# A conv-attention hybrid on eight cores: the last dynamic convolutions, the weights' load and the norm ahead of the feed-forward in another order

## The chip, the cores and the metric

The program runs on all eight cores of one Trainium2 chip. Every core gets all eight images (its own first) and all weights, works out every stage that needs statistics over the whole batch, and hands back its own image. The metric is the device time in microseconds of the slowest core; lower is better. The engines are PE (matmuls, transposes), DVE (elementwise work and reductions), ACT (activations and copies), POOL (elementwise work without PSUM) and SP (the queue that issues most transfers).

## The reference

`x` is 8 images of 16 x 16 tokens with 192 channels, float32. In order:

```
x = x + wavelet_gate_conv(group_norm(x))
x = x + attention_with_relative_positions(group_norm(x))      # 12 heads of 16, 256 tokens
t = t + dynamic_conv(layer_norm(t))
t = t + quantised_ffn(layer_norm(t))
t = t + causal_attention(layer_norm(t));  t = t + experts(layer_norm(t))
```

The two that matter here:

```
# dynamic_conv(query), K = 9 taps, 12 heads
dw   = depthwise_conv(query, dw_w)                # 9 taps
pw   = per_head_matmul(dw, pw_w) + pw_b
kern = per_head_matmul(pw * query, ak_w) + ak_b   # 9 logits per token and head
w    = softmax(kern)
v    = query @ pt_w.T + pt_b
out[token] = sum_k w[token, head, k] * v[token + k - 4]

# quantised_ffn(x): statistics over ALL tokens of all images come first
cs  = 2 ** round(log2(sqrt(max|x| per channel) / sqrt(max|w1| per channel)))
xq  = fake_quant(x / cs)                          # needs min and max of everything
h   = gelu(xq @ fake_quant(w1 * cs).T + b1);  out = fake_quant(fake_quant(h) @ fake_quant(w2).T + b2)
```

So nothing of the feed-forward's activations can begin before the last image has its dynamic convolution, its sum and its norm.

## The kernel before

It is written engine by engine: each engine has a program of its own and waits on semaphores, so the order within an engine is fixed by hand. The attention is a loop over 96 steps of (image, head) `i` with a tail up to step 110. Other work is hung into it by tables of steps (`NORM_AT`, `POINT_AT`, `KERN_AT`, `VALUES_AT`, `HALVES_AT`): norm (DVE), its transposes (PE) and copy (ACT), the depthwise taps of images 0 to 4 (ACT multiplies, POOL adds) and their merge on PE (`pointwise`, "mix"), the gate (DVE), and so on.

What is left when the loop ends is done by a list, `SLIDING`, of (name, number). Each engine goes through the whole list (`follow`) and does the items that it has a function for. Their names, which the prediction uses:

- `part`: a third of a convolution of images 5 to 7 (`convolve`), 36 matmuls of 96x256 in PE for each image; `mix`: the same for an earlier image whose taps are merged (`pointwise`)
- `turn`: transposes of a normed image (PE), copy into `qpad` (ACT); `norm`: the norm itself (DVE); `gate`: product with the query (DVE)
- `values`: `v` of an image (PE), copied by ACT into `v_tok`, then stored by SP to `v_rows` and loaded again as windows, 128 tokens x 9 x 192 (864 KB) for each half of an image (`load_windows`, L708); there are four window buffers
- `kernels`, `maxima`, `exponents`, `weights`: logits of two images (PE), their maximum (DVE), exponential (ACT), softmax (DVE)
- `slide n`: half `n` of 16; DVE multiplies the window by the weights (L2266). The nine products must then be summed: of the odd half by POOL (`sum_values`, six additions, L891 to L903), of the even half by a DVE reduction (L2274) where the image's number is below `SUMMED` = 5, and by PE (`sum_window`, nine accumulating matmuls with the identity, L1291, and one for the residual) from image 5 on
- `sum`: that sum on PE, and its copy by ACT; `ranges`, `quantise`: statistics of the feed-forward's weights and the rounding of `w2` (DVE), its transposes (PE)

Behind the list comes the norm ahead of the feed-forward, `ln2f`: the aggregates of 14 tiles and of the last two, then `norm_all` (DVE subtracts and multiplies, L1872; PE transposes, L1061; ACT copies, L1564; DVE takes maximum and minimum, L2323) over the eight images, and from the extremes a chain of small instructions to the scale of the feed-forward's input. SP loads the feed-forward's weights (`load_weights`, L691 to L694) after the last convolution, between the windows 13 and 14.

## Time and profile before

| | us |
|---|---|
| median of 3 runs | 558.94 (557.08 to 568.65) |
| the profiled execution | 559.12 |
| its span, slowest core (3) | 557.4 |
| spans of the eight cores | 546.8 to 557.4 |
| mean granted TensorE clock of the cores | 0.812 to 0.833 |

Shares of the span: PE 76%, PE's weight loads 55%, DVE 70%, ACT 41%, POOL 28%. How to read it: the shares are means over stages with different limits. The attention's scores are done at 266 us and its last head at 297; the feed-forward's first matmul starts at 422; the end of the dynamic convolutions and the norm lie between. In a timeline row the columns are start, duration, engine, source line, operation, destination and sources with their shapes, the count of instructions merged into the row, and in brackets the engine's idle time before it with what ended it.

### The profile page before, as it was taken

The page shows a single profiled execution, that of the slowest core. Times are in us where ns is not written, and L with a number is a line of the kernel's source. Part 1 is how long each engine was busy: PE and PEld are TensorE (multiplying, and loading weights), DVE is VectorE, ACT ScalarE, POOL GpSimd, SP SyncE. Part 2 cuts the span into 40 slices and gives each one's busy share as a digit, 9 for nine tenths or more (in the row PEclk, how much of TensorE's full clock was granted, in tenths as well). Part 3 has the DMA queues.
Part 4 walks back from the last instruction along what each step waited for, and adds up shares of the span by engine and source line. Part 5 has one row for each costly group of instructions (what it writes and reads, how often), then busy time and mean ns, then how long its engine had stood idle before and what let it go on. Part 6 is the DMA issues. An engine that isn't in the chain of part 4 may idle for free.

```text
span 557.4 us, 7343 instructions; the slowest of 8 cores (546.8 to 557.4 us)
## 1 busy us (share of the span) xinstructions
PE 425.9 (76%) x2469; PEld 307.1 (55%) x2469; DVE 390.0 (70%) x866; ACT 228.6 (41%) x469; POOL 154.3 (28%) x191
## 2 busy tenths in 40 slices
PE   3479799989788999899978699936518371775997
PEld 3343437379565766666856577835313070453796
DVE  5899637555776677777395959979877898863432
ACT  3355422152154559866762101000428740652331
POOL 4110114230106002355318643584200253000100
PEclk9659779788688799999967589977659766867799
DMA  5400005746786554320054125690000036500000
GB/s 132 98 2 1 0 0 171 239 127 184 219 239 159 144 143 143 86 62 3 31 185 170 56 91 194 204 281 16 2 0 0 0 108 130 159 0 2 0 3 14
DMA packets 36145, 52.96 MB, mean 95 GB/s; under 512 B 6374, under 2 KB 32060, under 8 KB 35084
## 3 DMA queue, kind: packets, MB, share of 16 engines
q1 hardware_dynamic: 34108, 48.95, 29.9%
q10 hardware_dynamic: 2000, 3.54, 2.1%
q8 instruction: 20, 0.33, 0.2%
q14 instruction: 17, 0.14, 0.1%
HBM read 37.42 MB, written 12.44 MB: 89 GB/s over the span
## 4 chain that ended last, share of the span: by engine, by line
PE 43%; DVE 30%; SPq 8%; DMA 6%; ACT 6%; issue 4%; POOL 2%; ACTq 0%; DVEq 0%; POOLq 0%
PE ps L1181 6%; PE ps L1252 4%; PE ps L1196 4%; PE ps L1492 3%; DVE arena L2407 3%; SPq L597 3%; PE ps L1236 3%; PE ps L1482 3%; DMA arena<-in_L_ffn_b_dram 2%; PE ps L1022 2%; PE ps L992 2%; SPq L585 2%; SPq L609 2%; DVE nmx L1895 2%; DVE arena L2323 2%
## 5 line engine op out<-in xcount | busy, mean ns | idle before, releaser
L1895 DVE TENSOR_REDUCE nmx<-ps 128x2 f32<-128x512 f32 x96 | 63.2, 679 | 30.7 <-PE ps L961 30.2
L1516 ACT ACTIVATE arena<-ps 128x512 f32<-128x512 f32 x96 | 56.1, 589 | 50.6 <-PE ps L979 50.0
L961 PE MATMUL ps<-k_slot,q_slot 112*128 112x256 f32 x192 | 46.8, 335 | 3.5 <-ACT arena L1653 2.2
L979 PE MATMUL ps<-q_slot,k_slot 114*128 114x256 f32 x192 | 45.8, 326 | 3.4 <-DMA q_slot<-nmx_rows 2.5
L961 PEld LDWEIGHTS ps<-k_slot,q_slot 112*128 112x128 f32 x192 | 33.5, 214 | 12.4 <-issue 4.6
L1181 PE MATMUL ps<-arena,wqkv 96*96 96x512 f32 x64 | 37.1, 738 | 2.1 <-ACT arena L1588 2.1
L979 PEld LDWEIGHTS ps<-q_slot,k_slot 114*128 114x128 f32 x192 | 32.7, 210 | 9.1 <-ACT arena L1516 4.9
L870 POOL TENSOR_TENSOR arena<-arena 96x256 f32<-96x256 f32 x30 | 20.7, 725 | 54.0 <-ACT arena L1698 54.0
L2266 DVE TENSOR_TENSOR arena<-arena 128x1728 f32<-128x1728 f32 x16 | 32.9, 2073 | 0.1
L992 PE MATMUL ps<-arena 128*17 128x256 f32 x384 | 27.9, 412 | 0.0
L1698 ACT ACTIVATE arena<-arena,dw_sb 96x256 f32<-96x256 f32 x60 | 26.6, 497 | 0.3 <-POOL arena L877 0.3
L2563 DVE SCALAR_TENSOR_TENSOR res<-ps,arena,res 128x192 f32<-128x192 f32 x32 | 11.9, 413 | 20.1 <-PE ps L1492 20.1
L1196 PE MATMUL ps<-arena,rel_bd 96*96 96x128 f32 x128 | 23.0, 352 | 2.5 <-DVE arena L2148 2.5
L1291 PE MATMUL ps<-arena,ident 128*128 128x192 f32 x54 | 14.4, 443 | 12.7 <-DVE arena L2266 12.7
L1252 PE MATMUL ps<-arena 96*96 96x256 f32 x108 | 24.0, 378 | 0.0
L1181 PEld LDWEIGHTS ps<-arena,wqkv 96*96 96x96 f32 x64 | 12.3, 201 | 21.0 <-issue 20.5
L891 POOL TENSOR_TENSOR arena<-arena 128x768 f32<-128x768 f32 x8 | 14.5, 1808 | 33.3 <-DVE arena L2266 33.1
L1196 PEld LDWEIGHTS ps<-arena,rel_bd 96*96 96x96 f32 x128 | 20.1, 186 | 6.5 <-issue 4.2
L795 POOL TENSOR_TENSOR gsm<-gsm,negh 96x8 f32<-96x8 f32 x4 | 7.0, 1743 | 58.0 <-DVE gsm L2004 58.0
L1564 ACT ACTIVATE arena<-ps 96x512 f32<-96x512 f32 (+1 forms) x10 | 5.8, 591 | 36.9 <-PE ps L1061 28.8
L1291 PEld LDWEIGHTS ps<-arena,ident 128*128 128x128 f32 x54 | 13.3, 271 | 13.5 <-DVE arena L2266 13.5
L1252 PEld LDWEIGHTS ps<-arena 96*96 96x96 f32 x108 | 17.6, 164 | 5.6
(339 smaller groups left out, 1052.3 us busy)
## 6 DMA issues: line engine op xcount, KB each, us to landing
arena<-v_rows SPq DMA_DIRECT2D x16, 864.0 KB, 6.4
q_slot<-scr_q_top SPq DMA_DIRECT2D x12, 192.0 KB, 4.4
k_slot<-scr_k_top SPq DMA_DIRECT2D x12, 192.0 KB, 3.5
arena<-in_L_ffn_w_dram SPq DMA_DIRECT2D x1, 2304.0 KB, 13.2
q_slot<-arena SPq DMA_DIRECT2D x18, 96.0 KB, 3.0
res<-in_x_dram SPq DMA_DIRECT2D x4, 384.0 KB, 6.4
v_rows<-arena SPq DMA_DIRECT2D x8, 192.0 KB, 2.0
arena<-in_L_ffn_w_dram SPq DMA_DIRECT2D x1, 1536.0 KB, 9.9
```

Of the source, the lines that this page charges most:

```text
L870: pool.tensor_tensor(taps[:, kc, n, :], taps[:, kc, n, :], taps[:, kc, half + n, :], ALU.add).then_inc(sp_depth, 1)
L961: last = nc.tensor.matmul(ps[:, SCORE_BANKS[j % 3], st * S:(st + 1) * S], q[0:-2, st * P:(st + 1) * P], k[0:-2, :], start=True, stop=True)
L979: last = nc.tensor.matmul(ps[:, 2 + i % 2, tt * S:(tt + 1) * S], k[:, tt * P:(tt + 1) * P], q[:, :], start=True, stop=True)
L992: last = nc.tensor.matmul(ps[32 * n:32 * n + V1_WIDE, 4, 0:S], values(i // NH, tt, i % NH), probs[:, i % 8, tt * S:(tt + 1) * S], start=tt ...
L1181: last = nc.tensor.matmul(ps[0:CH, bank, :], wqkv[0:CH, k, at:at + CH], xn[0:CH, k, n * BLK:(n + 1) * BLK], start=k == 0, stop=k == KC - 1)
L1196: last = nc.tensor.matmul(o, rel_bd[:, int(what == "rw"), i:i + IMG, :].rearrange("p k n -> p (k n)"), rhs, start=True, stop=True)
L1252: last = nc.tensor.matmul(ps[0:CH, CONV_BANK.get(b, 6), kc * S:(kc + 1) * S], merged_all[:, kc, k, :], qpad[0:CH, kc, b, k:k + S], start=k ...
L1291: nc.tensor.matmul(bank, ident[:, :], windows[2 * b % 4][:, k, :], start=k == 0, stop=False)
L1516: nc.scalar.activation(probs[:, i % 8, :], ps[:, 2 + i % 2, :], ACT.Exp).then_inc(a.p_ready, 1)
L1698: last = nc.scalar.activation(taps[:, kc, n, :], qpad[0:CH, kc, b, n:n + S], ACT.Identity, scale=dw_sb[:, kc, n:n + 1])
L1895: vec.tensor_reduce(mine, ps[:, SCORE_BANKS[j % 3], :].rearrange("p (t s) -> p t s", s=S), AX, ALU.max, negate=True).then_inc(a.mx_ready, 1)
L2266: vec.tensor_tensor(by_head, by_head, kern[:, half, :, :].rearrange("p h k -> p k h").unsqueeze(3).to_broadcast([P, KW, NH, D]), ALU.mult) ...
```

## The change

- `SLIDING` is written out by hand in a new order, with new names: `second` (POOL's sum of an odd half), `finish` (one image's statistics on DVE, its power and shift on POOL), `final_norm`, `final`, `extremes` (the norm `ln2f` of one image: by ACT, transposed by PE and copied by ACT, extremes by DVE), `range` (weights' statistics, apart for `w2` and `w1`) and `round` (rounding of `w2`, on ACT instead of DVE).
- `SUMMED` goes from 5 to 3: the even halves of images 3 and 4 are summed on PE too. From image 4 on (`SWAPPED`) the odd half is loaded and weighed before the even one.
- The hook tables change: norm 5 and 6, turn 5, gate 3, mix 4, halves 2 and 3 and a third of convolution 5 have other steps. Convolutions and mix 4 use banks 7 and 4 instead of 6 and 0, `ln2f` uses banks 6 and 7.
- The weights' load stands behind window 5 and no longer waits for the last convolution; some of the feed-forward's tiles lie elsewhere in the arena.

Diff, its core:

```diff
-        NORM_AT, TAPS_AT, POINT_AT = 42, 45, 64
+        TAPS_AT = 45
+        NORM_AT, TURN_AT = (42, 54, 66, 78, 90, 98, 104), (43, 55, 67, 79, 91, 101)
+        POINT_AT, GATE_AT = (64, 76, 88, 100, 103), (65, 77, 89, 101)
+        PART_AT = (107,)
         TAP_ADDS = KC * SPREAD // 2 + 2 * KC
         LAST_STEP = NB * NH + TAIL
-        KERN_AT = (85, 103)
+        KERN_AT, MAXIMA_AT, EXPONENTS_AT, WEIGHTS_AT = (85, 104), (86, 105), (87, 106), (89, 108)
         VALUES_AT = (84, 87, 92, 98)
-        HALVES_AT = (92, 95, 102, 105)
+        HALVES_AT = (92, 95, 101, 102)
         MERGE_AT = (90,)
         CONV_PARTS = 3
-        CONV_BANK, KERN_BANK = {5: 0, 6: 0}, (0, 0, 1, 0)
-        BESIDE = {4: ([("mix", 4), ("part", (5, 0)), ("values", 4)], [("gate", 4), ("norm", 6)]),
-                  5: ([("turn", 6), ("part", (5, 1)), ("part", (5, 2)), ("values", 5)], [("gate", 5), ("norm", 7)]),
-                  6: ([("turn", 7)], []),
-                  7: ([("kernels", 2), ("part", (6, 0)), ("part", (6, 1)), ("part", (6, 2))], [("maxima", 2), ("weights", 2)]),
-                  8: ([("part", (7, 0)), ("values", 6)], [("gate", 6)]),
-                  9: ([("part", (7, 1)), ("part", (7, 2))], [("gate", 7)]),
-                  10: ([("values", 7)], []),
-                  11: ([("kernels", 3)], [("maxima", 3), ("weights", 3)]),
-                  13: ([], [("ranges", 0)])}
-        SUMMED = 5
-        SLIDING = [("stats", 7)]
+        CONV_BANK, KERN_BANK, VALUES_BANK, FINAL_BANK = {4: 7, 5: 4, 6: 7, 7: 4}, 0, 1, 6
+        SUMMED, SWAPPED = 3, 4
+        SLIDING = [("stats", 7), ("values", 4), ("part", (5, 1)), ("finish", 0), ("slide", 4), ("part", (5, 2)), ("gate", 4), ("turn", 6),
+                   ("values", 5), ("slide", 5), ("part", (6, 0)), ("second", 2), ("norm", 7), ("gate", 5), ("turn", 7), ("finish", 1),
+                   ("part", (6, 1)), ("slide", 6), ("kernels", 2), ("range", 2), ("part", (6, 2)), ("maxima", 2), ("round", 2), ("slide", 7),
+                   ("values", 6), ("exponents", 2), ("weights", 2), ("second", 3), ("part", (7, 0)), ("range", 1), ("gate", 6), ("finish", 2),
+                   ("part", (7, 1)), ("part", (7, 2)), ("slide", 9), ("slide", 8), ("second", 4), ("values", 7), ("sum", 3), ("gate", 7),
+                   ("kernels", 3), ("final_norm", 0), ("final_norm", 1), ("finish", 3), ("sum", 4), ("maxima", 3), ("exponents", 3),
+                   ("weights", 3), ("final", 0), ("slide", 11), ("final", 1), ("slide", 10), ("second", 5), ("final_norm", 2),
+                   ("final_norm", 3), ("finish", 4), ("sum", 5), ("extremes", 0), ("extremes", 1), ("slide", 13), ("final", 2), ("final", 3),
+                   ("slide", 12), ("second", 6), ("final_norm", 4), ("extremes", 2), ("sum", 6), ("extremes", 3), ("finish", 5), ("slide", 15),
+                   ("final", 4), ("slide", 14), ("final_norm", 5), ("second", 7), ("final", 5), ("finish", 6), ("sum", 7), ("extremes", 4),
+                   ("extremes", 5), ("finish", 7), ("quantise", 0), ("final_norm", 6), ("final_norm", 7), ("final", 6), ("final", 7),
+                   ("extremes", 6), ("extremes", 7)]
+        def used(half):
+            return half + 1 if half // 2 < SWAPPED else half if half % 2 else half + 2
...
-        for n in range(len(HALVES_AT), 2 * NB):
-            before, behind = BESIDE.get(n, ([], []))
-            SLIDING += [*before, *([("sum", SUMMED)] if n == 2 * SUMMED + 1 else []), ("slide", n), *behind]
-            if n % 2 == 0 and n // 2 > SUMMED:
-                SLIDING.append(("sum", n // 2))
-        SLIDING.append(("quantise", 0))
...
-                sp.wait_ge(sp_conv, NB)
...
-                    for half in (2 * b - 2, 2 * b - 1):
+                    order = (2 * b - 2, 2 * b - 1) if b - 1 < SWAPPED else (2 * b - 1, 2 * b - 2)
+                    for half in order:
                         load_windows(half)
-            load_weights()
+                if b == 3:
+                    load_weights()
             sp.wait_ge(v_stored[(NB - 1) % 2], 16 * (NB // 2))
-            for half in (2 * NB - 2, 2 * NB - 1):
+            for half in (2 * NB - 1, 2 * NB - 2):
...
-                pool.wait_ge(sp_used, half + 1)
+                pool.wait_ge(sp_used, used(half))
...
-            follow(slide=sum_values)
-            norm_powers(ln2f, NB - 1)
-            pool.wait_ge(ln2f.veps_ready, ln2f.index + 2)
-            pool.tensor_tensor(rstd[:, 2 * NB - 2:], veps[:, 2 * NB - 2:], negh[:, 0:2], ALU.pow).then_inc(ln2f.rstd_ready, 1)
+            def final_power(b):
+                pool.wait_ge(ln2f.veps_ready, ln2f.index + b + 1)
+                tiles = bass.ds(b * 2, 2)
+                step(pool.tensor_tensor(rstd[:, tiles], veps[:, tiles], negh[:, 0:2], ALU.pow))
+                pool.tensor_tensor(bnst[:, tiles, 1], bnst[:, tiles, 0], rstd[:, tiles], ALU.mult).then_inc(ln2f.rstd_ready, 1)
+            follow(second=lambda b: sum_values(2 * b + 1), finish=final_power)
...
-                after(pe, sp_ca, min(b - 1, SPREAD_BATCHES))
+                after(pe, sp_ca, min(b - 1, 4))
                 pe.wait_ge(ln2.ut_ready, ln2.first + b + 2)
+                if b == 6:
+                    pe.wait_ge(att.added, NB)
...
-                pe.wait_ge(att.added, min(b + 4, NB))
-                pe.wait_ge(ln2.ut_ready, ln2.first + min(b + 4, NB + 2))
-                if b == NB - 1:
-                    pe.wait_ge(sp_ca, b)
+                if b in CONV_BANK:
+                    pe.wait_ge(att.mx_ready, NB * NH)
+                else:
+                    pe.wait_ge(att.added, b + 4)
+                    pe.wait_ge(ln2.ut_ready, ln2.first + b + 4)
                 for kc in range(KC):
-                    bank = ps[0:CH, 6, kc * S:(kc + 1) * S]
+                    bank = ps[0:CH, CONV_BANK.get(b, 6), kc * S:(kc + 1) * S]
...
-                    pe.wait_ge(ln2.ut_ready, ln2.first + (NB + 2 if b == NB - 1 else b + 3))
-                    pe.wait_ge(sp_sub, 2)
-                    if b in CONV_BANK:
-                        after(pe, sp_ca, b if b > SPREAD_BATCHES else 0)
+                    pe.wait_ge(ln2.ut_ready, ln2.first + b + 3)
+                    if b == 5:
+                        pe.wait_ge(att.o_copied, 3 * NB)
+                    else:
+                        pe.wait_ge(sp_ca, b - 1)
...
-                pe.wait_ge(f_w2q_ready, 1)
+                pe.wait_ge(sp_ca, NB)
+                pe.wait_ge(f_w2q_ready, 2)
...
+                      hooks((TURN_AT, turn_norm), (POINT_AT, pointwise), (KERN_AT, kernels), (VALUES_AT, conv_values),
+                            (PART_AT, lambda n: convolve((5, n)))))
+            def final_turn(b):
+                pe.wait_ge(ln2f.u_ready, ln2f.first + b + 1)
+                pe.wait_ge(ln2f.ut_ready, ln2f.first + max(b + 1, 2))
+                if b == 1:
+                    pe.wait_ge(sp_ca, 7)
+                for kc in range(KC):
+                    for st in range(2):
+                        last = nc.tensor.transpose(ps[0:CH, FINAL_BANK + b % 2, kc * S + st * P:kc * S + (st + 1) * P],
+                                                   o_norm[:, b % 2, st, kc * CH:(kc + 1) * CH], ident[:, :])
+                last.then_inc(ln2f.tr_ready, 1)
+            follow(turn=turn_norm, part=convolve, kernels=kernels, values=conv_values, sum=sum_window, final=final_turn,
                    quantise=turn_weights)
-            norm_transposes(ln2f, 0)
...
+            def round_w2(_):
+                act.wait_ge(f_w2q_ready, 1)
+                for kc in range(KC):
+                    nc.scalar.activation(f_w2q[:, kc, :], f_w2[:, kc, :], ACT.Identity, bias=fs[0:CH, 60:61], scale=fs[0:CH, 78 + kc:79 + kc])
+                for kc in range(KC):
+                    last = nc.scalar.activation(f_dcs[:, kc, :], ident[0:CH, 0:CH], ACT.Identity, scale=fs[0:CH, 76 + kc:77 + kc])
+                last.then_inc(f_w2q_ready, 1)
+            def final_norm(b):
+                act.wait_ge(ln2f.rstd_ready, ln2f.first + b + 1)
+                act.wait_ge(ln2f.tr_ready, ln2f.first + b + 1)
+                if b < 2:
+                    act.wait_ge(att.ot_ready, NB)
+                for t in (2 * b, 2 * b + 1):
+                    last = nc.scalar.activation(o_norm[:, b % 2, t % 2, :], res[:, t, :], ACT.Identity, bias=bnst[:, t, 1:2],
+                                                scale=rstd[:, t:t + 1])
+                last.then_inc(ln2f.u_ready, 1)
+            def final_copy(b):
+                act.wait_ge(ln2f.tr_ready, ln2f.first + b + 3)
+                nc.scalar.activation(u_t[:, :, b * S:(b + 1) * S], ps[0:CH, FINAL_BANK + b % 2, :].rearrange("p (k s) -> p k s", s=S),
+                                     ACT.Copy).then_inc(ln2f.ut_ready, 1)
+            def copy_weights(_):
+                act.wait_ge(f_w2tr, 1)
+                for i in range(3):
+                    nc.scalar.activation(f_w2t[:, 2 * i:2 * i + 2, :],
+                                         ps[:, 2 + i, 0:2 * C].rearrange("p (t c) -> p t c", c=C), ACT.Identity, bias=fs[:, 61:62])\
+                      .then_inc(f_w2t_ready, 1)
+                nc.scalar.activation(f_s2row[:, :], ps[:, 5, 0:C], ACT.Copy).then_inc(f_w2t_ready, 1)
+            follow(turn=copy_norm, exponents=kernel_exponents, values=copy_values, sum=copy_sum, round=round_w2, final_norm=final_norm,
+                   final=final_copy, quantise=copy_weights)
...
-            act.wait_ge(sp_added, adds(NB))
-            norm_out(ln2f, lambda b: u_t[:, :, bass.ds(b * S, S)])
...
+            def weight_range(layer):
+                if layer == 2:
+                    dve.wait_ge(f_loaded, 64)
+                    f_step(vec.memset(fs, 0.0))
+                    vec.memset(f(60), MAGIC)
+                    vec.memset(f(61), -MAGIC)
+                    f_step(vec.tensor_reduce(f(74, 2, CH), f_w2, AX, ALU.max, apply_absolute_value=True))
+                    f_step(vec.tensor_scalar(f(76, 2, CH), f(74, 2, CH), 1.0 / 127.0, QEPS, ALU.mult, ALU.max))
+                    vec.reciprocal(f(78, 2, CH), f(76, 2, CH)).then_inc(f_w2q_ready, 1)
+                else:
+                    vec.tensor_reduce(f_wm, f_w1.rearrange("p j c -> p c j"), AX, ALU.max, apply_absolute_value=True).then_inc(f_wmr, 1)
...
-                if st and b:
-                    sum_statistics(b - 1)
             def sum_statistics(b):
                 dve.wait_ge(sp_added, adds(b + 1))
                 after(dve, sp_first, b + 1 - SUMMED)
+                tiles = slice(2 * b, 2 * b + 2)
                 for t in (2 * b, 2 * b + 1):
                     last = vec.bn_stats(bnst[:, t, :], res[:, t, :])
+                f_step(last)
+                for t in (2 * b, 2 * b + 1):
+                    last = vec.bn_aggr(mv[:, t, :], bnst[:, t, :])
+                f_step(last)
+                vec.tensor_scalar(bnst[:, tiles, 0], mv[:, tiles, 0], -1.0, None, ALU.mult)
+                vec.tensor_scalar(veps[:, tiles], mv[:, tiles, 1], 1e-5, None, ALU.add).then_inc(ln2f.veps_ready, 1)
+            def extremes(b):
+                dve.wait_ge(ln2f.ut_ready, ln2f.first + b + 3)
+                for n, op in enumerate((ALU.max, ALU.min)):
+                    last = vec.tensor_reduce(uext[:, n, :, b], u_t[:, :, b * S:(b + 1) * S], AX, op)
...
-            attention(att, 0, NB, hooks((29, norm_variances), (NORM_AT, norm_batch), (POINT_AT + 1, gate_query),
-                                               (tuple(i + 1 for i in KERN_AT), kernel_maxima),
-                                               (tuple(i + 4 for i in KERN_AT), kernel_softmax), (HALVES_AT, weigh_values), (MERGE_AT, merge_taps)))
+            attention(att, 0, NB, hooks((29, norm_variances), (HALVES_AT, weigh_values), (NORM_AT, norm_batch), (GATE_AT, gate_query),
+                                        (MAXIMA_AT, kernel_maxima), (WEIGHTS_AT, kernel_softmax), (MERGE_AT, merge_taps)))
             follow(slide=weigh_values, stats=last_statistics, norm=norm_batch, gate=gate_query, maxima=kernel_maxima,
-                   weights=kernel_softmax, ranges=weight_ranges, quantise=quantise_weights)
-            def sum_variances(first, batches):
-                tiles = range(2 * first, 2 * (first + batches))
-                for t in tiles:
-                    last = vec.bn_aggr(mv[:, t, :], bnst[:, t, :])
-                f_step(last)
-                some = slice(tiles[0], tiles[-1] + 1)
-                vec.tensor_scalar(veps[:, some], mv[:, some, 1], 1e-5, None, ALU.add).then_inc(ln2f.veps_ready, 1)
-            sum_variances(0, NB - 1)
-            sum_statistics(NB - 1)
-            sum_variances(NB - 1, 1)
+                   weights=kernel_softmax, range=weight_range, finish=sum_statistics, extremes=extremes)
...
-            norm_all(ln2f, step, False, after_batch=lambda b: extremes(b - 1) if b else None, variances=False)
```

Here `bank` offsets, the views of the arena and the removed helpers `weight_ranges`, `quantise_weights` and `sum_variances` are left out.

## Rows read from the trace of the kernel before

**Rows 1.** Windows: busy PE, PEld, DVE, ACT, POOL; clock, DMA share, GB/s

```profile
286.00:300.00 14.00, 12.31 (x66) 8.23 (x66) 9.61 (x15) 8.11 (x20) 5.11 (x8) 0.58 0.43 142
300.00:322.00 22.00, 14.76 (x54) 11.62 (x53) 19.14 (x25) 1.64 (x3) 16.90 (x17) 0.60 0.26 90
322.00:358.00 36.00, 35.76 (x182) 28.48 (x181) 28.35 (x35) 3.72 (x7) 14.17 (x16) 0.96 0.46 165
358.00:382.00 24.00, 11.30 (x53) 10.54 (x52) 19.40 (x20) 1.11 (x3) 15.39 (x13) 0.81 0.70 209
382.00:406.00 24.00, 14.35 (x67) 10.72 (x65) 21.93 (x64) 8.09 (x15) 10.41 (x13) 0.64 0.01 1
```

**Rows 2.** Timeline of PE: start, length, instruction, count, idle before

```profile
305.15 1.09 PE L1220 MATMUL ps<-ident,useg 128*96 128x128 f32 x4 [2.64 <-DVE useg L2194]
306.04 3.59 PE L1266 MATMUL ps<-ak_bd,arena 96*128 96x108 f32 x16
...
318.15 2.85 PE L1236 MATMUL ps<-arena,merged 96*96 96x256 f32 x6 [3.18 <-DVE res L1927]
...
325.06 2.77 PE L1252 MATMUL ps<-arena 96*96 96x256 f32 x12
...
338.58 10.53 PE L1252 MATMUL ps<-arena 96*96 96x256 f32 x48
```

**Rows 3.** Timelines of DVE, then POOL, around the first window sums

```profile
302.33 0.87 DVE L2202 SCALAR_TENSOR_TENSOR arena<-ps,pw_b,arena 96x256 f32<-96x256 f32 x2 [5.32 <-PE ps L1237]
...
302.52 1.80 POOL L891 TENSOR_TENSOR arena<-arena 128x768 f32<-128x768 f32 x1
...
304.94 0.60 POOL L896 TENSOR_TENSOR res<-arena,res 128x192 f32<-128x192 f32 x1
305.51 2.71 POOL L898 TENSOR_TENSOR arena<-arena 128x384 f32<-128x384 f32 x1
```

**Rows 4.** Timelines of PE, then DVE: late sums and weighing

```profile
369.05 5.05 PE L1291 MATMUL ps<-arena,ident 128*128 128x192 f32 x18 [6.70 <-DVE arena L2266]
...
380.43 6.13 PE L1291 MATMUL ps<-arena,ident 128*128 128x192 f32 x18 [6.00 <-DVE arena L2266]
...
374.61 2.11 DVE L2247 TENSOR_REDUCE arena<-arena 128x192 f32<-128x1152 f32 x1 [2.58 <-DMA arena<-in_L_ffn_b_dram]
...
378.41 3.83 DVE L2266 TENSOR_TENSOR arena<-arena 128x1728 f32<-128x1728 f32 x2
```

**Rows 5.** Timelines of ACT, PE, DVE: the tail

```profile
386.96 0.33 ACT L1720 ACTIVATE res<-ps 128x192 f32<-128x192 f32 x1 [12.17 <-PE ps L1292]
389.26 1.52 ACT L1731 ACTIVATE arena<-ps,arena 128x384 bf16<-128x384 f32 x3 [1.97 <-PE ps L1309]
...
403.13 0.59 ACT L1564 ACTIVATE arena<-ps 96x512 f32<-96x512 f32 x1 [1.17 <-PE ps L1061]
...
387.35 1.21 PE L1303 MATMUL ps<-ident,arena 96*128 96x96 f32 x12 [0.42 <-ACT res L1720]
...
402.01 1.09 PE L1061 MATMUL ps<-ident,useg 128*96 128x128 f32 x4 [0.68 <-DVE useg L1872]
...
388.23 0.61 DVE L2285 BATCH_NORM_STATS2 bnst<-res 128x6 f32<-128x192 f32 x2
...
389.24 1.25 DVE L1872 TENSOR_SCALAR useg<-res,mv,rstd 128x192 f32<-128x192 f32 x4
...
403.06 0.42 DVE L2330 TENSOR_REDUCE arena<-ps 96x2 f32<-96x256 f32 x1
403.39 2.46 DVE L2323 TENSOR_REDUCE arena<-arena 96x2 f32<-96x512 f32 x4
```

**Rows 6.** Lines grouped (286 to 406), then landing of window loads (L708)

```profile
L2266 DVE TENSOR_TENSOR arena<-arena 128x1728 f32<-128x1728 f32 x16 | 32.9, 2073 | 0.1
...
L2274 DVE TENSOR_REDUCE arena<-arena 128x96 f32<-128x864 f32 x10 | 16.5, 1646 | 0.2
...
DMA to landing us min/median/max: 4.4/6.4/12.1
```

## What the change is predicted to do

> **What bounds the kernel now.** The views were read in this order: the busy shares in 40 slices and the chain that ended last, to place the change; busy time by stretch; the timelines of PE, DVE, POOL and ACT from 286 to 406 us; the lines grouped by source for the mean cost of one. The profiled execution took 559.12 us; its span is 557.4, so 1.7 us lie around it. The median of the three runs, 558.94, is 0.2 us below that execution.
>
> The change rewrites 286 to 406 us and nothing behind. [rows 1] is that part in five stretches. DVE is busy for 98.4 us of the 120 (9.61 + 19.14 + 28.35 + 19.40 + 21.93) and idle for 21.6. PE is full only from 322 to 358 (35.76 of 36), at a granted clock of 0.96. The part has two halves. Up to 382.2 us sixteen window halves are weighed (the two last end at 378.41 + 3.83, [rows 4]). From there to 405.85 ([rows 5]) lies a tail in which DVE starts little before the last image is summed: PE's last sum ends at about 386.9, then come the last norm of all eight images one after another (DVE 0.6, PE 1.09, ACT 0.59, and DVE again 1.23 to 1.28 for the extremes, in turns), and the chain runs through every one.
>
> **The change part by part.** I follow the new order on each engine's own queue.
>
> *Early part, one stall gained.* On DVE, slide 2 now stands ahead of gate 3. Its multiply can start at about 297.6 (the window was loaded while DVE idled up to 302.33, [rows 3]) and ends at 299.5. But its reduction waits for POOL's addition of image 0 (`sp_added`), which ends at 304.94 + 0.60 = 305.5, since POOL reaches these sums only behind the taps, at 302.52 [rows 3]. Queued behind it on DVE is gate 3, and for gate 3 waits PE's turn 5. So: reduction to 307.2, gate 3 to 308.1, against PE's turn 5 at 305.15 before [rows 2]. Cost for PE 3 us. Then PE has turn 5, turn back 23, mix 4 and the logits ("kernels 1") one behind the other. PE stood idle before 305.15 and ran at half clock from then to 325 (a merge group of six took 2.85 us, the 16 logit matmuls 3.59, so about 1.9 at full clock, [rows 2]); busy from 318.15 on, it was fast at 325.06, so I let it be slow for 7 us after 308.1. Mix 4 ends at 316.0, the logits at 317.9. DVE has done slide 3 (to 311.7) and norm 6 (312.9), and waits 5.0 us. Maxima, exponents, weights, the last projection and its statistics follow to 324.1; before, this point came at about 319, but mix 4 and a third of convolution 5 were still to be done by PE. Mix 4 in its own bank (7 instead of 6) removes PE's 3.18 us before 318.15 [rows 2].
>
> *Middle part, about even.* From 324.1 DVE has no long wait: finish 0, slides 4 and 5 (1.95 + 1.65 each), gates, norm 7 to 334.1, finish 1, slide 6 to 338.2, w2's range, maxima 2, slide 7, weights 2, w1's range to 347.8, gate 6, finish 2, slides 9 and 8 to 354, gate 7. PE runs beside it: values 4, convolution 5, turn 6, values 5 to 330.65, convolution 6 in parts (a third is 2.6 us as in 10.53 / 4, [rows 2]), convolution 7 to 350.7, values 7 to 352.0, sum 3 to 355.6. Work by DVE up to the last slide: before 76.5 us (the first four stretches of [rows 1]: 9.61 + 19.14 + 28.35 + 19.40). Removed: four halves' reductions of images 3 and 4, 4 x 1.65 = 6.6 [rows 6]. Added: extremes of images 0 to 3, 4 x 1.25 = 5.0 (from 2.46 for two, [rows 5]); aggregates, epsilon and the negated mean apart for six images, about 0.5 each (from 388.23 to 389.24 is 1.0, of it 0.61 statistics, [rows 5]), 3.0. Net +1.4: 77.9. Waits: about 1.5 before 299.5, then 6.0, 5.0, 0.6 (exponents 1), 0.9 (projection), 1.2 (finish 3 waits for sum 3's copy). 286 + 77.9 + 15.2 = 379.1; the walk with its later small waits gives 380.4 for slide 14. Before it was 382.2.
>
> *Weights' load.* Four transfers move from behind the windows to behind window 5 on SP, about 305 us, and take SP some 5 us in which nothing is ready to store. DVE's wait of 2.58 before 374.61 [rows 4] goes, and windows 12 to 15 no longer share the engines (share 0.70 in 358 to 382, [rows 1]). Without that cover, windows 6 and 7 would be late; they are only issued at about 324.
>
> *Windows 10, 12, 14.* Their buffers are now freed by PE's sums: sum 3 at 355.6, then 6.4 us for a load [rows 6] gives 362, when DVE comes for slide 10 at 362.9. Sum 4 ends at 361.0, load 12 at 367.4, needed 370.7. PE idles 2.6 us ahead of sum 5, and [rows 4] show what a sum costs after idling: 5.05 and 6.13 for the taps alone, and 386.96 - 380.43 = 6.5 for the last one whole ([rows 4, 5]); at the full clock I take 3.6. Sum 5 ends at 371.0 and load 14 at 377.4, needed at 378.4. All three are just hidden; each microsecond more would be a DVE wait.
>
> *Tail.* After the last slide (380.4) PE sums image 7: 6.6 at the low clock. Copy 0.4 (to 387.5; 387.3 before). Then as in [rows 5]: w2's transposes to ACT's start 1.9 to 2.2, copies 1.75, ACT's final norms 6 and 7 2 x 0.7 (two of the 0.33 us copies each), PE's turn 1.1, ACT's copy 0.6, extremes 1.25, the 0.42 reduction that now stands last, hops 0.3: 9.0. Ends at 396.5, against 405.85. ACT's rounding of w2 and of the scales lies under slide 7; in the old kernel it lay on DVE under PE's last sum, so it is worth nothing. Six images' norm is what has gone from the path. Gain 9.4.
>
> *Port.* From image 4 on the odd half is weighed first, so POOL's 1.80 us addition starts with DVE's even multiply. The mean of the 16 multiplies is 2.07, 1.95 is usual, and POOL's second addition took 2.71 at 305.51 when the two met [rows 3, 6]. I take half a microsecond for each of two new meetings near the end, hence 8.6 in all; bounds are 0 (never exclusive) and 0.8 x 4 = 3.2. Beside this stands the Trainium skill, "SBUF — State Buffer", section "Who interferes with whom": an elementwise DVE instruction with two SBUF inputs and a GpSimd instruction exclude each other, and the later one blocks fully. By it all four meetings would cost, 3.2 us, and the gain would be 6.2; the trace agrees with the mechanism in the 2.71.
>
> Span 557.4 - 8.6 = 548.8, execution 550.5, and on the median about 550.
>
> **Rivals.**
> (A) As told: 550. Chance 0.48.
> (B) PE stays at the high clock in sums 5 to 7 (3.0 us on sum 7 and, with sum 5 earlier, no wait at slide 14) and DVE's early wait for the logits is 2 to 3 us shorter: gain 13 to 15, 544 to 546. For: only idle stretches of 1 to 2.6 us lie between PE's pieces. Against: both later sums before were slow [rows 4]. Chance 0.24.
> (C) PE's clock falls in the middle. PE waits 0.9 us for norm 7 at 333 and 0.4 for gate 4 at 330. If the clock falls there as after the 2.64 us at 305.15 [rows 2], PE does half its work for 7 us (3.5 us lost), sum 3 ends at 359, finish 3 and slide 10 wait 3.5 more; one or two such falls leave a gain of 2 to 5: 554 to 557. Chance 0.16. The Trainium skill, "TensorE: Matmul & The Clock Gate", section "HAM oscillation — how this bites in real kernels", says that an array left waiting between bursts drops to half rate and begins each burst slow; by that rule (C) or worse is the likelier. The trace agrees for idle stretches of 2.6 us and up.
> (D) Nothing moves: the stall at slide 2 and late windows eat the tail's gain: 557 to 562. The stall's place and size are read from rows, 5 us, but it must grow by 9. Chance 0.06.
> (E) Slower: PE is slow through most of convolutions 6 and 7. In [rows 1] 322 to 358 has 35.8 us of work at 0.96; a microsecond of it at half clock costs one more. With 9 us to give back and 11 more to be 2% slower, 20 us of this work must run slow: 571 and above. It decides from six falls of 7 us on, at 3.5 us each. Against: PE's queue there has few waits on DVE. Chance 0.06.
>
> **How the numbers follow.** The time is that of (A), 550. The range takes (A), (B) and (C): 542 to 558. About 2% is what a measurement of this kernel can tell from no change: 547.8 and 570.1. (B) and a fifth to a quarter of (A) lie below: 0.36. (E) above, with a little for what I have not seen: 0.07. The rest: 0.57.
>
> **What would show it.** DVE idle some 6 us between slide 2's multiply and its reduction, and 5 us before maxima 1; PE's turn 5 at about 308. Sum 3 ends at about 356. The last slide's multiply ends at about 380, and the instruction that gives the power its input comes 16 us later (24 before). ACT's final norms of images 0 to 5 lie ahead of the last sum. No wait of DVE for the weights' load. From `f_pow` on, everything has the same length. Wrong would make it: the last slide later than 385 (then (C) or (D)), windows 10, 12 or 14 as what ends a DVE wait of over 2 us, or a granted clock under 0.8 between 325 and 356.

## The result, and the profile after

| | us |
|---|---|
| before, median of 20 runs | 559.27 |
| after, median of 20 runs | 555.37 (551.66 to 575.37) |
| ratio after to before | 0.9935, 95% interval 0.9915 to 0.9954 |
| profiled execution, slowest core (2), span | 553.4 |

The change makes the kernel 3.6 us faster (0.0065 x 559.27). 550.0 was forecast, a gain of some 9 us. The measured time lies in the range and is "within 2%", but more than half of the gain did not come. In some executions of either kernel the cores of one die run at a lower granted clock and the time is longer (up to 575.37 us after the change); the ratios leave these out.

The same windows as in [rows 1], after the change (busy PE, PEld, DVE, ACT, POOL; clock, DMA share, GB/s):

```profile
286.00:300.00 14.00, 9.49 (x66) 6.23 (x66) 13.28 (x22) 8.26 (x20) 6.04 (x7) 0.88 0.39 142
300.00:322.00 22.00, 15.00 (x72) 11.87 (x71) 10.29 (x14) 1.64 (x3) 16.11 (x18) 0.77 0.52 149
322.00:358.00 36.00, 35.04 (x198) 29.62 (x197) 32.87 (x62) 8.16 (x16) 23.61 (x23) 1.00 0.42 151
358.00:382.00 24.00, 14.54 (x74) 13.42 (x73) 20.92 (x30) 6.69 (x15) 17.70 (x13) 0.86 0.48 176
382.00:406.00 24.00, 10.04 (x50) 8.76 (x50) 11.59 (x28) 7.95 (x16) 12.19 (x16) 0.66 0.00 0
```

DVE has 88.95 us of work here (98.4 before). The four reductions that PE took over did leave it: six are left, 9.8 us together, of ten and 16.5 us [rows 6]. The last norm's multiplications (5.2 us before) are on ACT now too. PE's granted clock is 1.00 (2.4 GHz) through the middle. POOL, which I followed only up to its first sums, is busy for 75.65 us (62 before, from [rows 1]).

The early part, DVE's timeline (start, length, instruction, idle before and what ended it; so in all timelines below), for [rows 3]:

```profile
297.50 1.95 DVE L2304 TENSOR_TENSOR arena<-arena 128x1728 f32<-128x1728 f32 x1
306.62 1.62 DVE L2312 TENSOR_REDUCE arena<-arena 128x96 f32<-128x864 f32 x1 [7.17 <-POOL res L898]
308.16 0.86 DVE L2247 SCALAR_TENSOR_TENSOR arena<-ps,pw_b,arena 96x256 f32<-96x256 f32 x2
...
317.89 0.61 DVE L2265 TENSOR_REDUCE arena<-ps 128x48 f32<-128x432 f32 x1 [3.83 <-PE ps L1275]
```

This is the forecast stall: slide 2's reduction waits 7.17 us for POOL, and gate 3 behind it ends at 309.0. The tail is another matter. DVE, for [rows 4, 5]:

```profile
377.78 1.71 DVE L2327 TENSOR_SCALAR bnst<-mv 128x2 f32<-128x2 f32 x1
379.40 0.15 DVE L2328 TENSOR_SCALAR veps<-mv 128x2 f32<-128x2 f32 x1
379.47 4.20 DVE L2304 TENSOR_TENSOR arena<-arena 128x1728 f32<-128x1728 f32 x2
385.89 0.62 DVE L2322 BATCH_NORM_STATS2 bnst<-res 128x6 f32<-128x192 f32 x2 [2.22 <-POOL res L905]
...
403.22 0.42 DVE L2352 TENSOR_REDUCE arena<-ps 96x2 f32<-96x256 f32 x1
403.56 0.15 DVE L2353 TENSOR_REDUCE arena<-arena 96x2 f32<-96x16 f32 x1
```

POOL in the same stretch (L893 to L905 are its sum of an odd half, L916 and L917 the power and the shift of an image's norm):

```profile
364.91 3.46 POOL L893 TENSOR_TENSOR arena<-arena 128x768 f32<-128x768 f32 x1 [5.67 <-DVE arena L2304]
368.44 0.59 POOL L895 TENSOR_TENSOR arena<-arena 128x192 f32<-128x192 f32 x1
369.11 6.31 POOL L900 TENSOR_TENSOR arena<-arena 128x384 f32<-128x384 f32 x1
...
377.65 1.80 POOL L893 TENSOR_TENSOR arena<-arena 128x768 f32<-128x768 f32 x1
379.53 2.33 POOL L895 TENSOR_TENSOR arena<-arena 128x192 f32<-128x192 f32 x1
381.94 2.58 POOL L900 TENSOR_TENSOR arena<-arena 128x384 f32<-128x384 f32 x1
...
385.81 0.70 POOL L916 TENSOR_TENSOR rstd<-veps,negh 128x2 f32<-128x2 f32 x1
...
389.30 1.00 POOL L900 TENSOR_TENSOR arena<-arena 128x384 f32<-128x384 f32 x1
```

And PE, then ACT (the norm of image 5):

```profile
387.86 1.09 PE L1334 MATMUL ps<-ident,o_norm 128*96 128x128 f32 x4 [8.45 <-ACT o_norm L1764]
388.74 5.23 PE L1298 MATMUL ps<-arena,ident 128*128 128x192 f32 x18
393.81 0.49 PE L1299 MATMUL ps<-res,ident 128*128 128x192 f32 x2
```

```profile
386.82 0.99 ACT L1764 ACTIVATE o_norm<-res,bnst,rstd 128x192 f32<-128x192 f32 x2 [6.78 <-POOL bnst L917]
```

Read them backwards. The last window half is weighed at 379.47 + 4.20 = 383.7, and PE could sum image 7 from there. It starts at 388.74, since final 5 (the turn of image 5) stands ahead of it in PE's queue. Final 5 waits for ACT's norm of image 5, that one for POOL's power of image 5 (385.81), and the power stands in POOL's queue behind the sum of image 6. That sum takes from 377.65 to 385.86, 8.2 us, and the one of image 5 from 364.91 to 376.76, 11.9 us; image 7's, with no multiplication of a window beside it, runs from 386.74 to 391.64, 4.9 us. L900 costs 1.00 us at 389.30, 2.58 at 381.94 and 6.31 at 369.11. POOL holds up DVE in turn: the two-element L2327 takes 1.71 us in place of 0.17, as L893 has just started (377.65, until 379.45). The chain of waits has POOL on it in this stretch:

```profile
362.87 1.97 DVE arena L2304
364.91 3.47 POOL arena L893
369.11 6.32 POOL arena L900
...
379.53 2.34 POOL arena L895
381.94 2.59 POOL arena L900
...
388.95 5.02 PE ps L1298 x18
```

For the comparisons below I take four marks from the timelines of all eight cores, as distances from the start of the first weighed half (median over the cores, one profiled execution each). "Joined" is the start of the first of the two reductions that take the extremes of all images together (403.56 above). The tail is the median of each core's own tail. Where PE sums both halves of image 7, "sum 7 starts" is the start of the second of the two sums.

| kernel | last half weighed | sum 7 starts | joined | tail (last half to joined) | ratio to before, 95% interval |
|---|---|---|---|---|---|
| before | +94.8 | +93.0 | +118.4 | 23.6 | |
| the prediction's walk | +94.3 | +94.3 | +110.4 | 16.1 | 0.984 (550 to 558.94) |
| after | +96.6 | +101.7 | +116.4 | 19.8 | 0.9935 (0.9915 to 0.9954) |
| final 5 late | +97.1 | +97.2 | +112.5 | 15.5 | 0.9863 (0.9829 to 0.9898) |
| gate 3 first | +94.2 | +99.3 | +113.7 | 19.5 | 0.9887 (0.9853 to 0.9921) |
| both of these | +94.3 | +94.4 | +109.6 | 15.3 | 0.9800 (0.9765 to 0.9836) |
| POOL's sums small | +94.6 | +96.6 | +110.8 | 16.3 | 0.9861 (0.9823 to 0.9899) |
| before, early weights | +92.6 | +90.8 | +116.2 | 23.6 | 0.9938 (0.9911 to 0.9965) |
| sums of 3 and 4 on DVE | +101.8 | +106.9 | +121.2 | 19.3 | 1.0051 (1.0016 to 1.0087) |
| even half first | +96.7 | +101.7 | +116.3 | 19.7 | 0.9943 (0.9910 to 0.9976) |
| both, small operations on POOL | +94.3 | +94.4 | +110.8 | 16.5 | 0.9866 (0.9833 to 0.9899) |
| both, step after extremes | +93.6 | +93.6 | +108.9 | 15.7 | 0.9821 (0.9792 to 0.9849) |
| both, odd halves on PE | +93.2 | +95.7 | +108.5 | 15.4 | 0.9789 (0.9762 to 0.9816) |
| both, odd halves on PE and step | +92.8 | +95.1 | +108.3 | 15.6 | 0.9830 (0.9795 to 0.9864) |
| both, whole norm last | +92.5 | +92.6 | +115.7 | 23.4 | 0.9947 (0.9916 to 0.9977) |

The marks of one execution are good to about 1 us (within a kernel the cores differ by 1 to 5); the verdicts rest on the ratios.

### The profile page after: what moved, and what is told of

It is laid out like the page before. It is cut to its first block, busy times and chain, and to the rows that moved or that the text cites. A ratio compares the mean times of both kernels' runs of the same rounds, so it can differ in the third digit from the quotient of the medians.

```text
span 553.4 us, 7438 instructions; the slowest of 8 cores (546.1 to 553.4 us)
## 1 busy us (share of the span) xinstructions
PE 420.9 (76%) x2509; PEld 306.3 (55%) x2509; DVE 378.3 (68%) x856; ACT 238.9 (43%) x491; POOL 166.3 (30%) x197
## 4 chain that ended last, share of the span: by engine, by line
PE 45%; DVE 27%; SPq 8%; issue 6%; ACT 5%; POOL 5%; DMA 3%; ACTq 0%; DVEq 0%; POOLq 0%
PE ps L1188 6%; PE ps L1203 4%; PE ps L1512 3%; SPq L598 3%; PE ps L1263 3%; PE ps L1502 3%; PE ps L1246 3%; DVE arena L2427 2%; DVE nmx L1940 2%; PE ps L1029 2%; PE ps L1298 2%; SPq L586 2%; PE ps L1128 2%; DVE arena L2445 2%; PE ps L999 2%
## 5 line engine op out<-in xcount | busy, mean ns | idle before, releaser
L986 PE MATMUL ps<-q_slot,k_slot 114*128 114x256 f32 x192 | 44.4, 317 | 2.0 <-DMA q_slot<-nmx_rows 1.1
L968 PEld LDWEIGHTS ps<-k_slot,q_slot 112*128 112x128 f32 x192 | 33.0, 211 | 18.9 <-DMA q_slot<-scr_relw_low 7.4
L872 POOL TENSOR_TENSOR arena<-arena 96x256 f32<-96x256 f32 x30 | 22.7, 788 | 52.2 <-ACT arena L1718 52.2
L986 PEld LDWEIGHTS ps<-q_slot,k_slot 114*128 114x128 f32 x192 | 31.5, 202 | 7.7 <-ACT arena L1536 5.2
L2304 DVE TENSOR_TENSOR arena<-arena 128x1728 f32<-128x1728 f32 x16 | 31.2, 1969 | 0.0
L999 PE MATMUL ps<-arena 128*17 128x256 f32 x384 | 26.3, 393 | 0.0
L2583 DVE SCALAR_TENSOR_TENSOR res<-ps,arena,res 128x192 f32<-128x192 f32 x32 | 11.9, 413 | 20.2 <-PE ps L1512 20.2
L1298 PE MATMUL ps<-arena,ident 128*128 128x192 f32 x90 | 20.7, 399 | 6.2 <-DVE arena L2304 6.2
L1298 PEld LDWEIGHTS ps<-arena,ident 128*128 128x128 f32 x90 | 19.5, 243 | 6.7 <-DVE arena L2304 6.7
L893 POOL TENSOR_TENSOR arena<-arena 128x768 f32<-128x768 f32 x8 | 16.1, 2012 | 13.4 <-DVE arena L2304 13.2
L1512 PE MATMUL ps<-arena 128*128 128x192 f32 x96 | 19.3, 337 | 0.8 <-DVE res L2583 0.6
```

Of the source, the lines that this page charges most:

```text
L968: last = nc.tensor.matmul(ps[:, SCORE_BANKS[j % 3], st * S:(st + 1) * S], q[0:-2, st * P:(st + 1) * P], k[0:-2, :], start=True, stop=True)
L986: last = nc.tensor.matmul(ps[:, 2 + i % 2, tt * S:(tt + 1) * S], k[:, tt * P:(tt + 1) * P], q[:, :], start=True, stop=True)
L999: last = nc.tensor.matmul(ps[32 * n:32 * n + V1_WIDE, 4, 0:S], values(i // NH, tt, i % NH), probs[:, i % 8, tt * S:(tt + 1) * S], start=tt ...
L1298: nc.tensor.matmul(bank, ident[:, :], windows[2 * b % 4][:, k, :], start=k == 0, stop=False)
L1512: last = nc.tensor.matmul(ps[:, 4 + e % 2, t * C:(t + 1) * C], m_hb[:, m % 4, t * P:(t + 1) * P], m_w2[:, m, :], start=m == ch[0], stop=m ...
L2304: vec.tensor_tensor(by_head, by_head, kern[:, half, :, :].rearrange("p h k -> p k h").unsqueeze(3).to_broadcast([P, KW, NH, D]), ALU.mult) ...
```

## The experiments

**Final 5 behind sum 7.** Is it the order on PE's queue that keeps PE from image 7?

```diff
-  ("final", 4), ("slide", 14), ("final_norm", 5), ("second", 7), ("final", 5), ("finish", 6), ("sum", 7), ("extremes", 4),
+  ("final", 4), ("slide", 14), ("final_norm", 5), ("second", 7), ("finish", 6), ("sum", 7), ("final", 5), ("extremes", 4),
```

> The changed kernel with one item moved in the list: PE's and ACT's turn and copy of image 5's last norm stand behind the sum of image 7 instead of ahead of it. Theory A (the tail hangs on POOL: image 5's power waits behind POOL's additions for image 6, and PE's last sum stands in its queue behind image 5's turn): the sum of image 7 starts right after the last slide, about 5 us earlier than the 388.7 of the changed kernel's slowest core; POOL's additions for image 7 then end last, so 2.5 to 4.3 us are saved: ratio to the kernel before about 0.987. Theory B (DVE's own work sets the end, PE and POOL fit in between): at most 0.5 us, ratio 0.993 as for the changed kernel.

Measured 551.35 us, 0.9863: 0.0072 below the changed kernel, 4.0 us. Sum 7 starts 0.1 us behind the last half instead of 5.1, and the tail is 15.5, where the prediction had 16.1. PE (core 3 of this kernel) now waits for DVE's last multiplication, and no longer for ACT:

```profile
380.93 6.13 PE L1298 MATMUL ps<-arena,ident 128*128 128x192 f32 x18 [4.32 <-DVE arena L2304]
```

**Gate 3 ahead of slide 2.** What does the early stall cost?

```diff
-  hooks((29, norm_variances), (HALVES_AT, weigh_values), (NORM_AT, norm_batch), (GATE_AT, gate_query),
+  hooks((29, norm_variances), (NORM_AT, norm_batch), (GATE_AT, gate_query), (HALVES_AT, weigh_values),
```

> The changed kernel with DVE's hooks in another order at step 101: gate 3 ahead of half 2 instead of behind it. Theory A (the early stall is carried to the end, since DVE has no reserve in the middle): PE's turn 5 starts near 304 instead of 309, DVE's wait of 3.8 us ahead of the second logits' maxima goes, and 3 to 4 us are saved, ratio about 0.987. Theory B (the stall is absorbed later, by PE's convolutions or the windows' loads): under 1 us, ratio 0.992 to 0.993.

Measured 553.04 us, 0.9887: 0.0048 or 2.7 us less. The last half is weighed 2.4 us earlier and the tail is nearly unchanged (19.5 beside 19.8): the stall costs about what the walk gave it (3 us). Taken by itself the ratio doesn't quite tell this from the changed kernel, as the intervals touch (0.9921 is the upper end here, 0.9915 the lower end there).

**Both.** Do the two add up?

> Both of the two moves at once on the changed kernel: gate 3 ahead of half 2 (DVE), and image 5's turn behind the sum of image 7 (PE, ACT). Alone they gave 0.989 and 0.986 against 0.9935 for the changed kernel, that is 2.7 and 3.9 us from the first weighed half to the joined extremes. Theory A (one is early, one is late in one chain): they add up, 109.8 us for that distance and a ratio of 0.981 to 0.982. Theory B (both remove the same waiting, PE coming late to the tail): about the better one alone, 112.4 us and 0.986.

Measured 547.41 us, 0.9800: 0.0135 below the changed kernel, against 0.0072 + 0.0048 = 0.0120 for the parts. Within the intervals they add up, so they lie one behind the other. This version beats both kernels.

**POOL's sums of images 5 to 7 nearly taken away.** Every instruction stays, with 8 of 192 columns.

```diff
+                few = slice(0, 8 if b > 4 else C)
-                pool.tensor_tensor(gsum, window[:, 0:4, :], window[:, 4:8, :], ALU.add).then_inc(sp_added, 1)
+                pool.tensor_tensor(gsum[:, :, few], window[:, 0:4, few], window[:, 4:8, few], ALU.add).then_inc(sp_added, 1)
...
```

> The changed kernel with POOL's additions for images 5, 6 and 7 cut to 8 of 192 channels (this leaves out most of the sum of the odd halves). Theory A (POOL blocked by DVE's multiplications is what delays the tail): images 5 and 6 are ready for their norm at once, DVE's instructions that met POOL's (0.85 to 1.75 us for one that takes 0.17) are short, and the end comes 6 to 9 us earlier: ratio 0.977 to 0.983. Theory B (DVE's own work or PE's clock): 0 to 2 us, ratio above 0.989.

Measured 552.64 us, 0.9861, with the early stall still in it: 4.1 us less than the changed kernel, between the two theories (0.977 to 0.983, and above 0.989). The last half is weighed at +94.6 and the extremes are joined at +110.8: the prediction's walk had +94.3 and +110.4. So most of what the walk lacked has to do with POOL's sums. The edit takes away POOL's own work as well as its meetings with DVE and doesn't tell the two apart, and sum 7 still starts 2.0 us behind the last half, since final 5 stands ahead of it here too. POOL's timeline (core 1) shows how little work it takes to be held up:

```profile
368.85 0.70 POOL L917 TENSOR_TENSOR rstd<-veps,negh 128x2 f32<-128x2 f32 x1
369.63 5.24 POOL L918 TENSOR_TENSOR bnst<-bnst,rstd 128x2 f32<-128x2 f32 x1
...
383.50 0.70 POOL L917 TENSOR_TENSOR rstd<-veps,negh 128x2 f32<-128x2 f32 x1
384.29 0.19 POOL L918 TENSOR_TENSOR bnst<-bnst,rstd 128x2 f32<-128x2 f32 x1
```

A product of two elements a partition takes 0.19 us, and 5.24 in the place where L900 stood. So the delay doesn't grow with the work of the instruction that is held.

**Only the weights' load.** The kernel before with its four transfers (w1, w2 and the two biases) behind window 5 on SP, without the wait for the last convolution and with the places in the arena that their tiles have after the change:

```diff
-                sp.wait_ge(sp_conv, NB)
...
-            load_weights()
+                if b == 3:
+                    load_weights()
```

> The kernel before with one part of the change alone: the feed-forward's weights loaded behind window 5 (with the new places of its tiles), no wait for the last convolution. Theory A: DVE's wait of 2.6 us ahead of the weights' maxima goes and, since DVE is what bounds that stretch, 2 to 3 us are saved: ratio 0.995. Theory B (that wait only hides another one, the window loads or PE's sums): ratio 0.998 to 1.002.

Measured 556.28 us, 0.9938, all of the changed kernel's gain (0.9935) by itself. DVE's 2.58 us of [rows 4] is gone (core 1 of this kernel):

```profile
368.68 0.61 DVE L2285 BATCH_NORM_STATS2 bnst<-res 128x6 f32<-128x192 f32 x2
...
369.45 2.16 DVE L2247 TENSOR_REDUCE arena<-arena 128x192 f32<-128x1152 f32 x1
```

The other parts of the change together are worth nothing that these intervals show, then. That is a sum of gains and losses, which the next ones take apart.

**Sums of images 3 and 4 back on DVE.** `SUMMED, SWAPPED = 5, 5` in place of `3, 4` (slides 8 and 9 in the order even, odd; PE and ACT leave out the sums of these images).

> The changed kernel with the even halves of images 3 and 4 summed by DVE again (and image 4's even half weighed first again). Theory A (DVE's work is the bound up to the last slide): 4 reductions of 1.65 us come back, POOL gets two additions more, and the last slide ends 6 us later: distance from first half to joined extremes 121 to 123 us, ratio 1.003 to 1.006. Theory B (those sums only moved: PE's sums delay the buffers of windows 10 and 12 and finish 3 and 4, so that DVE had waits there): 1 to 2 us later, ratio 0.995 to 0.997.

Measured 561.63 us, 1.0051: 0.0116 or 6.5 us above the changed kernel. The last half is weighed 5.2 us later, a little less than the 6.6 us of the four reductions [rows 6]. Handing the sums to PE is worth about what the walk took for it.

**Even half first throughout.** `SWAPPED = 8`, and slides, final windows and loads in that order: does it matter that POOL's sum starts with DVE's second multiplication?

> The changed kernel with the even half loaded and weighed first for images 4 to 7 as well. Theory A (odd first makes POOL's additions start together with DVE's next multiplication, and they exclude each other): POOL's additions for image 5 take about 5 us instead of 11, those for image 6 5 instead of 8, and image 5's norm is ready earlier: 1.5 to 3 us saved, ratio 0.988 to 0.991. Theory B (odd first gives POOL a head start of one multiplication, 1.95 us, which is worth more than the meetings cost): 1 to 2 us lost, ratio 0.996.

Measured 555.65 us, 0.9943: no difference from 0.9935, marks alike to 0.1 us, so neither theory holds (0.988 to 0.991, and 0.996). Image 5's sum on POOL takes 10.2 us instead of 11.9, but it starts a multiplication later; L900 of image 5 takes 6.3 us and image 6's sum 8.2 in both.

**DVE's small operations moved to POOL.** The negated mean and the epsilon, which POOL's sums block on DVE:

```diff
+                pool.tensor_scalar(bnst[:, tiles, 0], mv[:, tiles, 0], -1.0, None, ALU.mult)
+                step(pool.tensor_scalar(veps[:, tiles], mv[:, tiles, 1], 1e-5, None, ALU.add))
-                vec.tensor_scalar(bnst[:, tiles, 0], mv[:, tiles, 0], -1.0, None, ALU.mult)
-                vec.tensor_scalar(veps[:, tiles], mv[:, tiles, 1], 1e-5, None, ALU.add).then_inc(ln2f.veps_ready, 1)
```

> As the kernel with both moves, and the two small DVE instructions of each image's statistics (negated mean, epsilon) are done by POOL. Theory A (DVE's small instructions stand still while POOL's additions run: 0.85, 1.7 and 1.75 us for one of 0.17 at images 4 to 6, and they hold up the multiplications behind them): the last slide ends 3 to 4 us earlier, ratio 0.975. Theory B (DVE is held up there by POOL in any case, so the next multiplication waits instead): 0 to 1 us against both moves alone, ratio 0.980.

Measured 551.22 us, 0.9866, which is 0.0066 worse than the kernel with both edits; 0.975 or 0.980 was said. The last half is weighed no earlier, and here is why, DVE and then POOL (core 1):

```profile
373.05 1.96 DVE L2306 TENSOR_TENSOR arena<-arena 128x1728 f32<-128x1728 f32 x1 [2.53 <-DMA arena<-v_rows]
```

```profile
361.56 5.60 POOL L895 TENSOR_TENSOR arena<-arena 128x192 f32<-128x192 f32 x1
```

Without the small instructions DVE's reductions start earlier beside image 5's sum, and POOL's L895 is now held up (5.59 or 5.60 us on all eight cores, 0.59 before), where L900 was. L895 is the last to read window 11, and the load of window 15 waits for it, so on all eight cores DVE waits 0.6 to 2.8 us for that window. The tail is 1.2 us longer (16.5 beside 15.3), with two more instructions of POOL for each image on its path. The marks show 1.2 of the 3.7 us (0.0066); what makes up the rest is not shown.

**A step after the extremes.** In the kernel with both edits L900 of image 5 still takes 6.3 us. Here are DVE and POOL of its core 1, DVE first:

```profile
365.56 2.45 DVE L2334 TENSOR_REDUCE arena<-arena 96x2 f32<-96x512 f32 x4
367.94 3.81 DVE L2304 TENSOR_TENSOR arena<-arena 128x1728 f32<-128x1728 f32 x2
```

```profile
365.63 0.59 POOL L895 TENSOR_TENSOR arena<-arena 128x192 f32<-128x192 f32 x1
366.30 6.30 POOL L900 TENSOR_TENSOR arena<-arena 128x384 f32<-128x384 f32 x1
...
386.48 0.99 POOL L900 TENSOR_TENSOR arena<-arena 128x384 f32<-128x384 f32 x1
```

POOL stands still from 366.30, where only reductions run and the multiplication comes 1.6 us later; beside the reductions at 385.74, with no multiplication behind them, L900 takes 0.99. The edit lets DVE wait for its own reductions before it goes on:

```diff
-                if b == NB - 1:
-                    f_step(last)
+                f_step(last)
```

> The kernel with gate 3 first and final 5 late, and one edit more: after each image's pair of extremes (after images 0 to 6 too) DVE waits until its earlier instructions have ended before it goes on, so no window half's multiplication stands queued directly behind the two reductions. In the runs so far POOL's second instruction of image 5's sum (L900, 192 columns, 0.99 us when alone) took 6.3 us: 3.7 of it beside a multiplication of DVE, but some 1.6 us before that beside reductions only. Theory one: what holds POOL is the multiplication, and it already holds it while it is queued behind the reductions. Then L900 of image 5 takes 4.6 to 4.8 us or less, and the last additions of POOL end 1 to 2 us earlier; ratio 0.977 to 0.980. Theory two: reductions alone hold POOL too; then L900 stays at 6.3 and the time at that of the kernel without the edit (ratio 0.980), or up to 1 us longer by DVE's own waits.

Core 1 of this kernel, DVE and then POOL:

```profile
362.36 2.58 DVE L2334 TENSOR_REDUCE arena<-arena 96x2 f32<-96x512 f32 x4
364.98 4.15 DVE L2304 TENSOR_TENSOR arena<-arena 128x1728 f32<-128x1728 f32 x2
```

```profile
363.11 1.00 POOL L900 TENSOR_TENSOR arena<-arena 128x384 f32<-128x384 f32 x1
...
365.40 2.42 POOL L916 TENSOR_TENSOR rstd<-veps,negh 128x2 f32<-128x2 f32 x1
```

For image 5, L900 takes 0.99 or 1.00 us on all eight cores, and 6.30 or 6.31 on all eight without the step. The first theory holds for L900: it is held up while the multiplication is still queued behind the reductions. It is not held up by every such queue, as L895 just ahead of it, which starts with the first of the four reductions, takes its usual 0.59. POOL's last addition ends 2.5 us earlier (median over the cores). The time does not follow (0.9821 beside 0.9800, intervals that overlap, and 0.977 to 0.980 was said). Other instructions of POOL now meet the multiplications (L916 above; image 6's sum takes 8.3 us, 8.2 without the step), and in the tail DVE's longest waits are for ACT's copies (2.0 and 2.7 us on core 1), not for POOL's sum.

**Odd halves of images 5 to 7 on PE.**

```diff
+            def sum_odd(b):
+                pe.wait_ge(sp_used, 2 * b + 1)
+                bank = ps[:, 2 + b % 2, C:2 * C]
+                after(pe, sp_first, b - 1 - SUMMED)
+                for k in range(KW):
+                    nc.tensor.matmul(bank, ident[:, :], windows[(2 * b + 1) % 4][:, k, :], start=k == 0, stop=False)
...
```

> The kernel with gate 3 first and final 5 late, and the odd halves of images 5, 6 and 7 are summed by PE too, each into its bank beside the even half, and ACT copies both halves of an image at once. POOL has no sum left behind image 4; the buffer of the odd window comes free by PE's sum. Theory one (the tail of the changed kernel hangs on POOL's sums, which DVE's multiplications hold up): the waits of DVE's small instructions in the tail (1.7 us in place of 0.17) and of image 7's sum go, although PE has three more sums of 3.2 to 6 us each; all extremes are joined 106 to 108 us after the first weighed half's start (109.5 with POOL's sums), ratio 0.973 to 0.977. Theory two (POOL's sums lie hidden behind PE's, and the tail from the last slide is set by PE's last sum, the last norms and their hops): PE's three more sums lengthen the tail, since image 7 now needs both halves summed by PE behind the last slide; joined at 111 to 114, ratio 0.983 to 0.99.

Measured 546.05 us, 0.9789, joined at +108.5: between the two theories. DVE's small instructions are free of waits (0.17 us), but PE now has image 7 in two parts. The gain over the kernel with both edits (0.9800) is not clear of the intervals. PE (core 2) shows what these sums cost when PE doesn't idle ahead of them:

```profile
373.10 3.09 PE L1309 MATMUL ps<-arena,ident 128*128 128x192 f32 x18
...
376.35 3.09 PE L1300 MATMUL ps<-arena,ident 128*128 128x192 f32 x18
```

3.09 us for a half at a granted clock of 1.00, against 5.23 at 0.59 in the changed kernel. With both sums on PE the tail is as long as with one (15.4 and 15.3 us).

**Both of the last two edits.**

> Both edits together: the odd halves of images 5 to 7 summed by PE, and DVE's wait after each image's extremes. By either theory of the port nothing of POOL's is left for the queued multiplications to hold in the tail, so the wait can only cost: the ratio is that of the kernel without the wait, or up to 0.003 more. Should it be lower by 0.003 or more, the wait helps by something other than POOL's sums.

Measured 547.57 us, 0.9830: 0.0041 worse than without the step (0.9789), where up to 0.003 was said; the intervals overlap. So the step brings nothing where POOL has no sums left.

**The whole norm last again.** On the kernel with both edits, all final norms, turns, copies and extremes go behind sum 7; statistics and powers stay. It tells what the change's main idea is worth.

> The kernel with gate 3 first and final 5 late, and the last norm (ACT's final norms, PE's turns, ACT's copies, DVE's extremes) of all eight images stands behind image 7's sum again, in one piece; the statistics and powers stay where they are, image by image. What it moves ahead of nothing: the extremes of images 0 to 3, 4 x 1.25 = 5.0 us of DVE, leave the stretch before the last slide. Theory one (the norm image by image is the gain in the tail that the prediction named, and only its cost ahead was underrated): the last slide ends at +90 to +91 from the first weighed half's start (94.3 now), the tail behind it takes 22 to 24 us (15.2 now), all extremes are joined at +112 to +115 (109.5 now); ratio 0.985 to 0.991. Theory two (what six images' norm saves in the tail is paid back by the same work ahead of the last slide and by what it holds up there): joined within 1.5 us of 109.5, ratio 0.978 to 0.983.

Measured 555.86 us, 0.9947, so 0.0147 or 8.2 us slower. The last half is weighed 1.8 us earlier (3 to 4 were said; DVE waits 2.2 us for POOL's sum there, and on four cores 0.3 to 1.5 for window 15), and the tail is 8.1 us longer. DVE (core 5) takes the extremes of all eight images in a row:

```profile
389.67 10.71 DVE L2334 TENSOR_REDUCE arena<-arena 96x2 f32<-96x512 f32 x16 [2.79 <-ACT arena L1771]
```

The norm image by image saves what the prediction read in [rows 5], and the first theory holds; the ratio even lies above its range (0.985 to 0.991), as the work moved out of the stretch ahead gave back less.

## Why the prediction was right or wrong

The step that failed is the start of the tail: the prediction let PE sum image 7 directly behind the last half, and the sum came 5.1 us later, behind final 5, which hung on POOL. The term for the port, 0.8 us, was too small besides. The other parts held, with one wait overlooked.

- **Early part.** Right. Slide 2's reduction ends at 308.2 (307.2 was said), gate 3 at 309.0 (308.1), turn 5 starts at 309.12 (308), on a core whose first half starts at 286.87, 0.8 us later than the one of the walk. Maxima 1 start at 317.89 after a wait of 3.83 us (5.0). The 3 us of the stall show as 2.7 when it is taken away.
- **Middle part.** Right up to sum 3. PE's clock is 1.00 from 322 to 358, sum 3 ends at 355.2 (355.6), and what rivals (C) and (E) described did not happen. The Trainium skill, "TensorE: Matmul & The Clock Gate", section "HAM oscillation — how this bites in real kernels", by which (C) was the likelier, did not decide here: the windows from 322 to 358 have PE busy for 35.04 of 36 us, so no long idle stretch was left for it to act on. It agrees with the sums behind idle time: 5.23 us after 8.45 of idling but for one turn, 3.09 in a row of work.
- **From sum 3 to the last half.** Here +94.3 was in part luck. DVE waits 2.83 us for ACT's exponents of images 6 and 7, on all eight cores, and the prediction's list of waits doesn't have it (core 2, DVE and then ACT):

```profile
361.11 0.60 DVE L2275 TENSOR_REDUCE arena<-arena 128x48 f32<-128x432 f32 x1 [2.83 <-ACT arena L1726]
```

```profile
360.29 0.33 ACT L1740 ACTIVATE res<-ps 128x192 f32<-128x192 f32 x1 [2.96 <-PE ps L1299]
360.52 0.56 ACT L1726 ACTIVATE arena<-arena 128x432 f32<-128x432 f32 x1
```

  DVE had done its part of the input by 358.3, but the exponents stand in ACT's queue behind the copy of sum 4, which PE ends at 360.25. It is the same kind of step as final 5. By the walk sum 4 ends at 361.0 and DVE comes for slide 10 at 362.9, with the copy, the exponents, the softmax and slide 11 between, which don't fit. Slide 10 came at about 364.8, and from there the walk had more time than was needed (17.5 us; 18.9 in the trace, of it 2.6 of meetings with POOL). What the exponents would bring ahead of that copy, no run shows.
- **Weights' load.** Right: the 2.58 us went, and no transfer ends a wait of DVE between 322 and 386 us on any core. On its own it gives 0.9938.
- **Windows 10, 12 and 14.** Right: by the same reading none of them was late.
- **Port.** Here it is wrong, "half a microsecond for each of two new meetings near the end". The walk looked at the meeting of one multiplication with one addition and at what it costs DVE or POOL directly. It did not follow POOL's queue: five instructions a sum, three sums, and between them the powers on which ACT's norms depend. A sum that takes 4.9 us undisturbed (image 7's) took 11.9 and 8.2. What DVE pays before its last half is 0.68 us in L2327 at 367.55 (0.85 long), 1.54 at 377.78 (1.71) and 0.4 in the last two multiplications (4.20 for 3.83), 2.6 in all, and the last half is weighed at +96.6 in place of +94.3; without most of POOL's sums it is +94.6. The upper bound, 0.8 us for each of four meetings, has no row behind it: the addition of 2.71 us that the prediction names takes 0.99 undisturbed, so that meeting alone cost 1.7, and L900 of image 5 lost 5.3.
- **Tail.** The sizes are right, the start is wrong: "After the last slide (380.4) PE sums image 7". PE's queue has final 5 there, and I had put ACT's norms of images 0 to 5 ahead of the last sum without asking when POOL delivers the power of image 5. From the last half to sum 7 it takes 5.1 us instead of 0; moving final 5 alone brings back 4.0 us. From sum 7's copy to joined are 9.2 us (394.33 to 403.56), 9.4 were said, and the sum took 5.6 instead of 6.6. Six images' norm is worth 8.1 us of tail (23.4 beside 15.3).
- **The sum.** The walk had +110.4; +116.4 came. Of the 6.0, final 5 accounts for 3.9 (116.4 - 112.5) and what POOL costs DVE ahead of the last half for 2.0 to 2.3. Taking most of POOL's sums away gives back 5.6 (+110.8). On top, the gain was reckoned from the slowest core of one execution, whose extremes are joined at +119.8, where the median over the cores is +118.4: up to 1.4 us of the forecast may come from that choice of core. The measured 3.6 us is about 1.6 more than the marks of the one execution each show (118.4 - 116.4 = 2.0); the stretch behind the extremes varies by more than that between cores of one kernel (149.8 to 154.3 in the changed one), so I leave this rest open.
- **The rivals.** None of them is what happened. The measured 555.37 us lies between the 554 and 557 of (C), but that is coincidence: (C) lost its time to a falling clock in the middle, and the clock there was 1.00. (D) had a place for it, "eat the tail's gain", but named the stall and late windows, with 557 to 562. The mechanism that decided was in no rival: an order on PE's queue that waits for a third engine.

Most of POOL's delay can be laid to multiplications that were running. Image 5's sum loses 7.0 us: 1.7 in L893 beside a running multiplication, and 5.3 in L900, of which 1.6 pass before the multiplication at 370.75 starts. Image 6's loses 3.3, in L895 and L900, both beside the multiplications from 379.47 to 383.67. What stays open: why L895 runs freely beside the first reduction while L900, 0.7 us later, is held up, and why L900 of image 5 waits for both multiplications where L895 of image 6 waits for one. No run took DVE's multiplications away.

## What to carry to other kernels

When work is moved forward so that it overlaps, write down for every moved item which engine delivers its input, and what stands ahead of that in the delivering engine's queue; here an item of 1 us on PE held up a 5 us sum because it hung on POOL's queue two engines away. An item with a doubtful input belongs behind the work that sets the end, not ahead of it: that alone was worth 4.0 us, about as much as the whole change brought (3.6). And price a meeting of POOL with DVE's multiplications by the run of multiplications that can hold POOL up, on POOL's queue, not by the length of one instruction; and look what else waits for the held instruction (in one run above it was a window's load).

## What the runs showed of the hardware

- A POOL TENSOR_TENSOR (L900) that starts 0.7 us into DVE's four reductions is held up when two-input multiplications are queued behind them: 6.30 us, against 1.00 with a wait between reduction and multiplication, and 0.99 beside reductions alone. It ends 0.9 us after the multiplications (367.94 + 3.81 = 371.75; 366.30 + 6.30 = 372.60), which is about its own length, so it seems to begin its work only when they end. The instruction ahead of it, which starts with the first reduction, is not held up (0.59 us). The Trainium skill, "SBUF — State Buffer", section "Who interferes with whom", says that a reduction never contends on this chip and that issue order decides who blocks. The 0.99 us beside reductions alone agrees with the first; the 6.30 agrees with both if a multiplication can count before it starts.
- A short instruction is held up as well as a long one: a product of 128x2 took 5.24 us in place of 0.19.
- It works the other way too: a DVE TENSOR_SCALAR on 128x2 took 1.71 to 1.75 us in place of 0.17 beside POOL's L893 of 1.80 us. By the same section a DVE instruction of this sort can take the shared pair under certain conditions on its operands, and the trace agrees.
- PE's sum of one half (18 matmuls, 128x192) took 3.09 us at a granted clock of 1.00 (2.4 GHz) and 4.6 to 6.1 directly behind idle stretches of 3.8 us or more (in the changed kernel 6.05 behind 5.63 us, at a granted clock of 0.53 on the mean of that stretch; 0.50 would be 1.2 GHz throughout); behind an idle stretch of 0.60 us it took 3.19 at 1.00.
